# Graph attention, first head: who makes which mask and when, and products that nobody reads

**Trace summary.** The page is one execution under the profiler, slowest core; times in us unless marked ns, Lnnn a source line. Parts: engine busy times, 40 slices in busy tenths (PEclk is TensorE's granted clock), DMA queues, the critical chain, the costliest instruction groups (busy, mean ns, idle before and its releaser), DMA issues.

```text
span 537.0 us, 15347 instructions
## 1 busy us (share of the span) xinstructions
PE 513.0 (96%) x6778; PEld 463.7 (86%) x6778; DVE 472.1 (88%) x701; ACT 449.9 (84%) x487; POOL 32.1 (6%) x64
## 2 busy tenths in 40 slices
PE   9999997779999999999999999999999999999993
PEld 7888876669999999999999999999999999744542
DVE  3265999868999989999999999999999899888886
ACT  2677897799998899999999999999997869356664
POOL 3000000000000000000000000000000000024542
PEclk9999999589999999999999999999999999999997
DMA  8999972220202202021020201102022040014443
GB/s 287 374 395 324 362 184 39 84 80 2 80 2 81 81 2 80 2 81 49 35 80 2 81 9 73 81 2 81 2 81 79 4 139 2 1 59 141 134 138 117
DMA packets 30434, 52.76 MB, mean 98 GB/s; under 512 B 18336, under 2 KB 19616, under 8 KB 26400
## 3 DMA queue, kind: packets, MB, share of 16 engines
q1 hardware_dynamic: 29816, 51.26, 28.1%
q10 hardware_dynamic: 552, 0.52, 0.3%
HBM read 43.25 MB, written 4.33 MB: 89 GB/s over the span
## 4 chain that ended last, share of the span: by engine, by line
PE 72%; ACT 17%; DVE 9%; issue 2%; POOLq 0%; POOL 0%; ACTq 0%; DVEq 0%
PE sums L438 31%; PE bank L454 17%; ACT tring L569 12%; PE sums L509 10%; PE sums L361 9%; DVE tring L747 2%; ACT low L624 1%; PE sums L346 1%; ACT Vp L603 1%; DVE Vp L823 1%; PE bank L497 1%; PE sums L338 1%; DVE tring L742 1%; ACT tring L536 1%; DVE xp L817 1%
## 5 line engine op out<-in xcount | busy, mean ns | idle before, releaser
L569 ACT ACTIVATE tring<-abc,ab 128x2048 int8<-128x2048 f32 x149 | 290.3, 2028 | 0.0
L438 PE MATMUL sums<-Vp,tring 128*128 128x132 f16 x4096 | 249.0, 223 | 13.0 <-DVE tring L747 9.3
L438 PEld LDWEIGHTS sums<-Vp,tring 128*128 128x128 fp8e4 x4096 | 241.5, 99 | 17.8 <-DVE tring L747 12.6
L747 DVE TENSOR_TENSOR tring<-adj,tring 128x512 uint32<-128x512 uint32 (+1 forms) x265 | 168.2, 666 | 16.5 <-ACT tring L569 16.3
L454 PE MATMUL bank<-Vp,adj 128*128 128x132 f16 x2048 | 126.7, 222 | 0.7 <-DVE Vp L823 0.7
L454 PEld LDWEIGHTS bank<-Vp,adj 128*128 128x128 fp8e4 x2048 | 122.9, 97 | 1.2 <-DVE Vp L823 1.1
L742 DVE TENSOR_SCALAR tring<-abc,ab 128x2048 int8<-128x2048 f32 x91 | 116.3, 1279 | 0.0
L361 PE MATMUL sums<-Vp,abc 128*128 128x272 f32 x256 | 61.5, 393 | 0.0
L509 PE MATMUL sums<-abc,Vp 128*128 128x512 f32 (+1 forms) x136 | 57.5, 568 | 0.3 <-ACT Vp L670 0.3
L361 PEld LDWEIGHTS sums<-Vp,abc 128*128 128x128 f32 x256 | 47.3, 190 | 8.7
L509 PEld LDWEIGHTS sums<-abc,Vp 128*128 128x128 f32 x136 | 24.7, 190 | 22.9 <-issue 22.0
(11 more groups left out here) (96 smaller groups left out, 315.7 us busy)
## 6 DMA issues: line engine op xcount, KB each, us to landing
Vp<-in_adj_dram SPq DMA_DIRECT2D x16, 1024.0 KB, 7.7
abc<-a_rows SPq DMA_DIRECT2D x15, 1024.0 KB, 4.8
abc<-in_x_dram SPq DMA_DIRECT2D x16, 256.0 KB, 5.6
Vp<-in_x_dram SPq DMA_DIRECT2D x16, 256.0 KB, 3.1
out_dram<-Vp SPq DMA_DIRECT2D x16, 256.0 KB, 2.1
abc<-in_L_gnn_W_out_dram SPq DMA_DIRECT2D x1, 1024.0 KB, 5.4
Vp<-in_L_gnn_W_seq_dram ACTq DMA_DIRECT2D x2, 256.0 KB, 4.8
Vp<-in_L_gnn_W_seq_dram SPq DMA_DIRECT2D x2, 256.0 KB, 5.1
```

The costliest lines, as they stand in the source:

```text
L438: mm = pe.matmul(bank[b][:, c * 2 * VW:(c + 1) * 2 * VW], slot(jt)[:, it * P:(it + 1) * P].bitcast(F8), Vp[:, h, jt, :, :], start=(jt == 0 ...
L569: return act.activation(slot(jt)[:, columns], row(h)[:, columns], ACT.Sign, bias=ab[:, jt, H + h:H + h + 1], scale=-1.0)
L747: return dve.tensor_tensor(words, adj8[:, jt, columns].bitcast(U32), words, ALU.bitwise_and)
```

**Starting point.**

| | before |
|---|---|
| time, median of 3 (us) | 538.84 (537.93 to 538.99) |
| profiled execution: its time / its span (us) | 538.96 / 537.0 |
| TensorE matmul busy | 513.0 us, 96% |
| VectorE busy | 472.1 us, 88% |
| ScalarE busy | 449.9 us, 84% |
| one mask of 128 x 2048 on ScalarE (L569) | 2028 ns, x149 |
| one comparison of 128 x 2048 on VectorE (L742) | 1279 ns, x91 |
| mean granted TensorE clock | 0.979 |

**Computes.**

```python
seq = (x @ W_seq).reshape(N, H, DH)
score1 = einsum('nhd,d->hn', seq, a1)
score2 = einsum('nhd,d->hn', seq, a2)
scores = leaky_relu(score1[:, :, None] + score2[:, None, :], 0.2)
scores = scores + (1.0 - adj)[None] * -65500.0
attn = softmax(scores, axis=-1)
hidden = einsum('hij,jhd->ihd', attn, seq).reshape(N, 512)
out = layernorm(x + elu(hidden @ W_out + b_out))
```

**Change tried.** Masks 11 and 13 of head 0 go from ScalarE to VectorE. The places of the values of heads 1 to 3 in head 0 move, so that ScalarE's program has mask 9 ahead of its wait for the factors (`r_in`) and mask 10 ahead of the split of value set 2. Behind the products of tiles 4 to 14 of head 0 TensorE gets three products each of 128 x 256 into bank 6, which nobody reads; its wait for `Mb_ready` now stands at the start of head 0.

```diff
-DVE_TILES = ((1, 3, 4, 6, 7, 8), SIX, SEVEN, ...)
+DVE_TILES = ((1, 3, 4, 6, 7, 8, 11, 13), SIX, SEVEN, ...)
...
-VALUES_AT = ((3, 7, 11),) + ((1,),) * (H - 1)
-HIGH_AT = ((5, 9, 13),) + ((6,),) * (H - 1)
-LOW_AT = ((6, 10, 14),) + ((9,),) * (H - 1)
+VALUES_AT = ((2, 7, 10),) + ((1,),) * (H - 1)
+HIGH_AT = ((5, 10, 12),) + ((6,),) * (H - 1)
+LOW_AT = ((6, 9, 12),) + ((9,),) * (H - 1)
...
-            def warm(n):
+            def warm(n, into=bank[2]):
                 for _ in range(n):
-                    pe.matmul(bank[2][:, 0:2 * P], ones16[:, 0:P], ones16, start=True, stop=True)
+                    pe.matmul(into[:, 0:2 * P], ones16[:, 0:P], ones16, start=True, stop=True)
...
                 if h == 0:
+                    pe.wait_ge(Mb_ready, 1)
                     for jt in range(EARLY):
...
                     mask_products(h, jt, range(NT // 2 if h == 0 and jt < EARLY else 0, NT)).then_inc(t_free, 1)
+                    if h == 0 and EARLY // 2 <= jt < NT - 1:
+                        warm(3, bank[6])
...
-                    if h == 0 and jt == 5:
+                    if h == 0 and jt == 9:
                         act.wait_ge(r_in, 1)
                         act.activation(ab[:, :, 0:H], ab[:, :, 0:H], ACT.Exp, scale=SLOPE - 1.0).then_inc(r_out, 1)
```

More of the change, by code:

```diff
@@ L45 @@
 FIVE, SIX, SEVEN = (1, 4, 7, 10, 13), (1, 4, 6, 9, 11, 14), (1, 3, 6, 8, 10, 12, 14)
-DVE_TILES = ((1, 3, 4, 6, 7, 8), SIX, SEVEN, SEVEN, SIX, SIX, SIX, FIVE, SIX, SIX, SIX, FIVE, SIX, SEVEN, SEVEN, FIVE)
+DVE_TILES = ((1, 3, 4, 6, 7, 8, 11, 13), SIX, SEVEN, SEVEN, SIX, SIX, SIX, FIVE, SIX, SIX, SIX, FIVE, SIX, SEVEN, SEVEN, FIVE)
 MID, MID_AT = (0,) + (2,) * (H - 1), 7
```

**After the run.** New time over old: 0.9951, so close to no change.

| | before | after |
|---|---|---|
| time, median of 8 runs (us) | 538.91 (537.07 to 540.43) | 536.36 (535.53 to 536.86) |
| ratio after / before, 95% interval | | 0.9951 (0.9935 to 0.9968) |
| profiled execution: its time / its span (us) | 538.96 / 537.0 | 536.52 / 534.5 |
| TensorE / VectorE / ScalarE busy (us) | 513.0 / 472.1 / 449.9 | 509.9 / 474.2 / 446.3 |
| mean granted TensorE clock | 0.979 | 0.993 |

The kernel is faster by 0.49% (0.32 to 0.65%), 2.6 us. In the profiled pair the gain all lies in head 0.

What follows compares the result with a forecast made beforehand. In head 0 TensorE was taken to wait for masks from ScalarE and VectorE, and to be the limit afterwards. Gains of 3.4 and 0.7 us, in all 4.1, less some 0.3, gave 535.0 us, range 533.4 to 538.0.

Steps and rivals of the forecast that it cites:

- head 1's masks give back 0.3: Head 1: masks are made only just in time, since ScalarE and VectorE move less than TensorE; some 0.3 us lost.
- walking the two queues: Head 0, ScalarE and VectorE: VectorE's last join ends near 111.6 us, not 114.9, a gain of 3.3 us.
- The change fills those two waits with masks 9 and 10: Head 0, ScalarE: masks fill its waits of 2.88 us before the factors' exponential and 2.00 us before value set 2's split.
- What TensorE gains there should carry to the end: After 114.99 us: the chain is nearly all TensorE, dense up to 442 us, so its head 0 gain stays.
- 1.25 us a tile from 110.2 us: Head 0's last tiles on TensorE: adjacency products start near 113.5 us, where they started at 116.93, a gain of 3.4 us.
- With TensorE kept busier I expect full clock there, 0.7 us more: Start of the adjacency products: full clock instead of the earlier fall, where 128 took 8.24 us; 0.7 us gained.
- The way to slower: Head 0's last three tiles: the clock falls all the same, 1.94 us each, time 539.9 us; chance of slower 0.06.

**Why the prediction was right in its direction, and where its sum failed.**

The prediction was 535.0 us (533.4 to 538.0), 3.8 us faster; the change measured 2.6 us faster (536.36 us, ratio 0.9951). The direction, the range and the main part of the mechanism (earlier joins) held. The start of the products behind head 0 came later than forecast, one wait was not filled, and the part that the unread products (three behind each of tiles 4 to 14, which nobody reads) were to play is not borne out. By terms, forecast and measured: the adjacency products start earlier by 3.4 and 2.48 us, they take less by 0.7 and 0.59, head 1's masks give back 0.3 and nothing, and a later start of head 0, not forecast, took 0.51 in the profiled pair. The term taken off for nothing hid part of what was missing, which was luck.

- The main cause of the gain is that VectorE's last join of head 0 (the AND of a mask with the adjacency) starts 3.10 us earlier, counted from the start of head 0's long burst of mask products. It was forecast at 3.3 us by walking the two queues with the durations of the profile. It has two parts that partly cover each other: with the masks 11 and 13 back on ScalarE, the new places gave 1.89 us of it; with the old places back, masks 11 and 13 on VectorE gave 1.80 us. With the unread products taken out of the changed kernel it took 535.74 us, ratio 0.9922 (0.9895 to 0.9949) to the kernel before in the same session, so the gain does not need them.
- How 3.10 us of earlier joins become 3.06 us of an earlier head 1 in the changed kernel's trace can be added up from the traces. Before, the clock was low in head 0's last tile and in the adjacency products behind it; without that the stretch from the last join to head 1 is 1.44 us shorter (9.49 and not 10.93 us). Against it stand 0.49 us of low clock at tiles 11 and 12 (against a trace in which the clock was full there), 0.66 us of unread products behind the last tiles (gone when they were ended at tile 11), and 0.33 us because three joins come closer together than TensorE works them off (9.82 and not 9.49 us, without unread products). 3.10 + 1.44 - 0.49 - 0.66 - 0.33 is 3.06 us. Each of these rests on one trace.
- "The change fills those two waits with masks 9 and 10": half right. Of the wait of 2.88 us for the factors 0.89 us is left, but the wait of 2.00 us ahead of the split of value set 2 stayed, at 2.10 us, and one of 2.47 us appeared ahead of the split of value set 3. ScalarE's last mask of head 0 still ended where it was forecast.
- "What TensorE gains there should carry to the end": right. From the start of head 1 to the end of the span there are 411.8 us before and 411.9 after. I took 0.3 us off for masks of head 1 that come too late; nothing of that is seen, head 1's first 128 products take 7.37 us in both.
- The step that failed is the start of the adjacency products, "1.25 us a tile from 110.2 us", near 113.5 us, a gain of 3.4 us. It holds that TensorE has kept up until tile 13 and runs at full clock. (Three tiles of 0.92 us with two groups of unread products of 0.33 us between them are 3.42 us, so 113.6 us.) Measured, they start 2.48 us earlier, counted from the start of head 0 (27.06 us into it, not 29.54). The clock fell to 0.51 at tile 11, tiles 11 and 12 took 1.94 and 1.39 us with 0.64 us of unread products between them, and tile 13 began 23.65 us into head 0, 0.84 us later than I had it (110.2 us in the trace before is 22.81 us into it). With more unread products behind tiles 6 to 12 and the clock full there, tile 13 began 22.99 us and the adjacency products 26.58 us into head 0, so the low clock accounts for 0.48 of the 0.92 us that were missing. With none behind tiles 12 to 14, or with none at all, the same joins gave a start 25.92 us into head 0.
- "With TensorE kept busier I expect full clock there, 0.7 us more": the adjacency products took 7.65 us, not 8.24, 0.59 us. The size is right, the reason is not borne out: without any unread products in the changed kernel they took 7.65 us too. There TensorE worked through tiles 13 to 15 without a pause (2.94 us for the three), and the clock, low until tile 12, was full; why it rose there is not shown.
- The way to slower (the clock falls in spite of the unread products) came in part: it fell, but at tiles 11 and 12 and not at the last three, and cost 0.49 us of the gain. The 539.9 us forecast for it count three groups of unread products from tile 13 on where only two stand, 0.66 us too much.
- The unread products, a part of the change, did not pay beside the earlier joins: head 1 began 34.72 us into head 0 with them, 33.57 us without. Of this 1.15 us, 0.49 went in a trace in which they were more but the clock was full at tiles 11 and 12; the other 0.66, twice the 0.33 us of a group, went when those behind tiles 12 to 14 were left out. The fall of the clock at tile 11 is not tied to the program up to there: the kernel that differs only in the unread products behind tiles 12 to 14 ran tile 11 at full clock. In the kernel before, by themselves, they shortened the stretch from the last join to head 1 by 1.44 us in one trace, but the times (ratio 0.9990, 0.9972 to 1.0007) don't confirm it.
- The rest of the distance is ahead of head 0: in the profiled pair it began 0.51 us later after the change, and over eight profiled executions it began anywhere from 87.39 to 92.87 us, where the change does nothing; what varies there is not shown. Differences of less than about 1 us between these kernels therefore are not settled by their times.

**What to carry to other kernels.**

When a producer is made faster in front of an engine that is the limit behind it, work out when the consumer is done with the tile before the last one: here the last 1.2 to 1.3 us by which the joins came earlier gave 0.2 to 0.3 us in the traces with the clock full, since they came bunched and TensorE was behind. Unread products can stand beside a higher clock and still gain nothing: where TensorE waits for joins a full clock saves no time (head 1 began 33.57 us into head 0 with them up to tile 11 and with none), and behind the last tiles each group stands in the way for 0.33 us. Where the start of a stretch varies by microseconds from execution to execution, count from a common point inside the trace. That takes out the start, but not the clock: where it falls can differ from execution to execution, and one such fall was worth 0.49 us here, so a difference of that size between two single traces needs a look at the clock first.

**What the runs showed of the hardware.**

The granted clock is not fixed by the program alone. The changed kernel and the one that ended its unread products at tile 11 have the same TensorE work up to that tile, with 2.85 and 2.84 us busy in the same 5.00 us; the first then ran at 0.51 for 3.5 us and the second at 1.00. The second had run at 0.51 for 3.5 us earlier, counted from 7.33 us into head 0, where the first was at 1.00. The Trainium skill, page "TensorE: Matmul & The Clock Gate", section "Part 1: The HAM clock gate", says that the number of matmuls which run at the low clock at a kernel's start differs between runs of the same kernel; these two traces show such a difference in the middle of one. With the clock at 0.51 tile 11 took 1.94 us, and 1.09 us in the trace with the clock full; TensorE started it after a wait of 0.35 us in both; the second:

```profile
112.22 1.09 PE L438 MATMUL sums<-Vp,tring 128*128 128x132 f16 x16 [0.35 <-DVE tring L750]
```

With unread products the clock was low for less of head 0. From 7.1 to 20.1 us into head 0 the granted clock was 0.50 in the kernel before and 0.51 in the changed kernel without them, one trace each, and 0.83 to 0.97 in the six traces with them.

The Trainium skill, page "TensorE: Matmul & The Clock Gate", gives, in "Wait — 56ns, not 53.3ns?", the columns over 2.4 GHz and about 2.5 ns for a matmul at full clock, which would be an estimate of 57.5 ns for 132 columns; the trace agrees, 7.37 us for 128 of them are 57.6 ns each.
